# Ranking inside the attention's end: a unit's statistics, root and norm placed ahead of the gate and sends of the unit before it

### What does this kernel compute?

```python
x = x + attn_a(layernorm(x))     # 16 heads of 8, causal softmax
x = x + ffn(layernorm(x))        # latent attention, then one of four experts per token
x = x + attn_b(layernorm(x))     # state-space mixer
x = x + ffn(layernorm(x))

# ffn:
x = x + mla_attention(rmsnorm(x, norm1_w), ...)
x = x + moe(rmsnorm(x, norm2_w), ...)

def moe(x, gate_w, gate_b, W1, b1, W2, b2):
    logits = x @ gate_w.T + gate_b
    top = jnp.argmax(logits, axis=-1)
    onehot = jax.nn.one_hot(top, N_EXPERTS, dtype=x.dtype)
    h = jax.nn.relu(jnp.einsum('btd,ehd->bteh', x, W1) + b1)
    y = jnp.einsum('bteh,edh->bted', h, W2) + b2
    return jnp.einsum('bted,bte->btd', y, onehot)
```

### What was edited?

Unit `u` now begins at slot `5u` instead of `5u + 5` (the eighth unit still at 41.5), and its steps are spread over nine slots instead of five, so that neighbouring units overlap: the statistics of unit `u+1` come at slot 5 of unit `u`, its root at 6.5, both ahead of unit `u`'s gate (7.5) and of its rank, place and sends (9); unit `u+1`'s norm comes at 10.4, after them. The rows of zeros at the head of each expert's region in DRAM (four DMAs of 257 KB each, once) are issued by the sync engine when the first end of attention begins, and no longer after it.

```diff
-        ROUTE_FIRST, ROUTE_UNIT = 5, 5
+        ROUTE_FIRST, ROUTE_UNIT = 0, 5
...
             for c in range(NB - 1, NB + (3 if layer == 0 else 4)):
+                if layer == 1 and c == NB and eng is nc.sync:
+                    sp_e_pads(eng)
                 slot(None, c)
...
-        def sp_e_pads(sp, f):
-            if f > 0:
-                return
+        def sp_e_pads(sp):
             for e in range(NE):
                 sp.dma_start(rows_dram[e * REGION:e * REGION + TR, :].rearrange("(t p) c -> p t c", p=P),
                              W["c_pad"][:, :].unsqueeze(1).broadcast_to([P, 2, RW])).then_inc(S["r_pads"], 16)
...
-        ROUTE_AT = {"stats": 0, "rstd": 0, "src": 1, "norm": 2, "T": 2, "hT": 2, "gate": 3.5, "route": 3.5, "sums": 3.5,
-                    "rank": 5, "place": 5, "send": 5}
+        ROUTE_AT = {"stats": 0, "rstd": 1.5, "src": 2, "norm": 5.4, "T": 6, "hT": 6, "gate": 7.5, "route": 7.5, "sums": 7.5,
+                    "rank": 9, "place": 9, "send": 9}
...
-        sp_e_part = (nothing, sp_t_part, sp_e_pads, sp_t_back)
+        sp_e_part = (nothing, sp_t_part, nothing, sp_t_back)
```

### What did one profiled run look like?

One profiled execution on the slowest core, in us unless ns is written; L12 is line 12 of the kernel. 1 busy time (PEld: TensorE's weight loads), 2 busy tenths in 40 slices (PEclk: granted clock), 3 DMA queues, 4 the chain that ended last, 5 costly groups with the idle time before them and its releaser, 6 DMA issues. The chain is left out here.

```text
span 1643.3 us, 36688 instructions
## 1 busy us (share of the span) xinstructions
PE 1344.9 (82%) x11318; PEld 978.4 (60%) x11318; DVE 993.4 (60%) x2725; ACT 728.7 (44%) x1638; POOL 501.4 (31%) x1023
## 2 busy tenths in 40 slices
PE   2788888999999997663895889856999999755497
PEld 1455566667777775443684666644677777534386
DVE  1666666678888885323234888845788888422232
ACT  1255545545555553220562666631455555221263
POOL 4111111122332332223243333342323322232244
PEclk9699999999999996555897999985899999556599
DMA  7444444432332331001322000002223323100221
GB/s 211 110 122 119 118 116 118 121 99 85 92 102 83 93 96 54 27 26 58 99 74 61 1 1 0 0 0 77 80 85 95 96 83 99 36 32 26 78 80 44
DMA packets 120004, 123.14 MB, mean 75 GB/s; under 512 B 44470, under 2 KB 100663, under 8 KB 119756
## 3 DMA queue, kind: packets, MB, share of 16 engines
q1 hardware_dynamic: 84796, 101.55, 21.7%
q0 software_dynamic: 5504, 12.63, 2.2%
q10 hardware_dynamic: 29584, 7.47, 2.1%
HBM read 81.58 MB, written 39.62 MB: 74 GB/s over the span
## 5 line engine op out<-in xcount | busy, mean ns | idle before, releaser
L635 ACT ACTIVATE PR<-bank 128x512 f32<-128x512 f32 x576 | 338.1, 595 | 320.9 <-PE bank L737 163.5
L459 DVE TENSOR_REDUCE NM<-bank 128x2 f32<-128x512 f32 x384 | 256.7, 685 | 60.1 <-PE bank L737 58.2
L733 PE MATMUL bank<-w_c_masks,w_c_identb 128*128 128x256 bf16 x768 | 224.4, 292 | 32.9 <-DMA k_tile<-k_dram 27.7
L801 PE MATMUL bank<-PR,VP 128*32 128x256 f32 (+1 forms) x3072 | 183.2, 361 | 0.0
L462 DVE TENSOR_REDUCE NM<-bank 128x4 f32<-128x512 f32 x192 | 132.0, 688 | 67.5 <-PE bank L743 67.3
L740 PE MATMUL bank<-w_c_masks,w_c_identb 128*128 128x512 bf16 x384 | 158.7, 413 | 12.1 <-ACT PR L635 6.5
L737 PE MATMUL bank<-k_tile,q_tile 72*128 72x256 bf16 x768 | 160.0, 292 | 0.0
L737 PE MATMUL bank<-q_tile,k_tile 75*128 75x256 bf16 x768 | 158.9, 290 | 0.0
L801 PEld LDWEIGHTS bank<-PR,VP 128*32 128x32 f32 x3072 | 85.3, 116 | 84.9 <-issue 51.6
L540 POOL TENSOR_TENSOR parts<-rest,parts 128x256 bf16<-128x256 f32 x96 | 64.5, 672 | 229.4 <-DVE parts L444 229.4
L733 PEld LDWEIGHTS bank<-w_c_masks,w_c_identb 128*128 128x128 bf16 x768 | 80.1, 104 | 71.0 <-issue 36.6
(11 more groups left out here) (226 smaller groups left out, 2672.7 us busy)
## 6 DMA issues: line engine op xcount, KB each, us to landing
q_tile<-q_dram SPq DMA_DIRECT2D x96, 288.0 KB
k_tile<-k_dram SPq DMA_DIRECT2D x288, 96.0 KB
row_tile<-rows_dram SPq DMA_DIRECT2D x38, 257.0 KB, 2.9
q_dram<-parts SPq DMA_DIRECT2D x144, 64.0 KB, 2.0
k_dram<-parts SPq DMA_DIRECT2D x144, 64.0 KB, 2.6
a_dram<-QKVG ACTq DMA_DIRECT2D x16, 384.0 KB, 4.7
RT<-a_dram SPq DMA_DIRECT2D x48, 128.0 KB, 2.7
w_e_w<-e_w SPq DMA_DIRECT2D x1, 2048.0 KB, 8.0
```

The source lines that it names most:

```text
L459: dve.tensor_reduce(NM[:, b.m, h:h + 3:2, 1], src[:, :].rearrange("p (h k) -> p h k", h=2), AX.X, ALU.max, negate=True).then_inc(S["score_ ...
L635: act.activation(PR[:, u % PR_RING, :], bank[ST_BANK[u % 2]][:, :], ACT.Exp, scale=SCALE).then_inc(S["exps_done"], 1)
L733: pe.matmul(dst[:, :].rearrange("p (h t) -> p h t", h=2)[:, :, full * P:(full + 1) * P], identb[:, :], mask[:, 0:2, :], start=True, stop=F ...
L801: mm = pe.matmul(bank[YACC_BANK][rows, end - cols:end], VP[b.m][:, place:place + V_WIDTH], PR[:, v % PR_RING, at:at + cols], start=(q == 0 ...
```

### What were the times without the change?

| | before |
|---|---|
| median of 3 runs | 1643.11 us (1633.09 to 1650.09) |
| profiled execution, its own time | 1645.09 us |
| span of the profiled execution | 1643.3 us |
| TensorE matmul busy | 1344.9 us (82%) |
| VectorE busy | 993.4 us (60%) |
| ScalarE busy | 728.7 us (44%) |
| GpSimd busy | 501.4 us (31%) |
| mean granted TensorE clock, as a share of full speed | 0.86 |

### What was predicted before the run?

The prediction took a unit's chain, not any engine, to bound both attention ends, the next root waiting behind GpSimd's sends. Gains of 88 - 20 + 17 = 85 us gave 1558 us, range 1518 to 1596 us.

### What happened to the run time?

Faster: a run takes 5.3% less time than it did.

| | before | after |
|---|---|---|
| median | 1643.52 us (1633.09 to 1650.09, 4 runs) | 1554.72 us (1552.73 to 1558.15, 4 runs) |
| ratio of the times | | 0.9467, 95% interval 0.9415 to 0.952 |
| span of the profiled execution | 1643.3 us | 1552.4 us |
| TensorE matmul busy | 1344.9 us | 1329.0 us |
| mean granted TensorE clock | 0.86 | 0.878 |

The kernel became faster by 5.3%; the profiled spans differ by 90.9 us. Lines of the changed kernel are two higher than before in this part: the norm is L1100, the transposition L1116, the sends L1196.

The account below looks back on a forecast made before the run.

Parts of the forecast that it names:

- The wait removed: Both attention ends: of TensorE's 104.0 us idle before transpositions about 88 us goes; two eighth-unit waits of some 8 us stay.
- The new waits: Both attention ends: TensorE meets gate, choice and rank sooner one behind another, 1 to 2 us for 14 units, 20 us lost.
- The clock: Attention ends at half speed: if closer work lifts TensorE's clock in part of them, 15 to 40 us return, 17 counted.
- The other rival: Attention ends: clock stays at half speed, first units cannot go much under 15.5 us of TensorE work, gain nearer 55 us.
- The zero rows: Their 1 MB moves into a stretch with DMA share 0.05, formerly behind the last unit's chain; given nothing.
- The way to a slower kernel: Earlier statistics and norms on VectorE delay last batch's score maxima, chain bound gate to place: near 1662 us; slower over 1%: 0.03.

### Why was the prediction right, and which of its terms were mis-sized?

The forecast was 1558 us (1518 to 1596), as a sum of 88 us of wait removed, 20 us of new waits, 17 us given back by the clock, and nothing for the zero rows. Measured were 1554.72 us.

- **The main cause** is the place of the root in GpSimd's order. Before, GpSimd sent a unit's four parts and only then computed the next unit's root; VectorE's norm and TensorE's transposition waited for it, with attention matmuls queued behind the transposition. After the change 1.2 us pass from the end of a place to the next norm where 8.1 us passed, and the two ends together shrank from 333.33 to 238.12 us. Moving statistics and root alone ahead of the preceding unit's rank, place and sends took a kernel with the old order from 1650.68 to 1569.43 us. With transposition, gate and rank at the new slots but the old order of root and sends, nothing was gained (1.0038 of the time before), and with the root alone put back behind the sends the changed kernel took 1653.45 us.
- **The wait removed** was forecast as 88 of 104.0 us, leaving two waits of 8 us for the eighth unit of each end. TensorE's idle time before the transpositions fell by 77.1 us, to 26.9 us. This term was a little too large: the other fourteen units kept 15.9 us, which the forecast put at nothing, while the two eighth units' waits fell from 7.8 to 5.5 us each, which it had let stand. The list of waits of TensorE in the changed kernel's first end (engine, line <- releaser: us, times, longest; L1116 is the transposition, released by the norm L1100, and L1172 the rank, released by the choice L1150):

```profile
PE bank L1116 <- DVE row_tile L1100: 13.7, 5, 5.5
PE bank L1172 <- DVE OH L1150: 5.2, 5, 1.3
```

  The longest, 5.5 us, is the eighth unit's; the other four, of the first three units and the sixth, make 8.2 us.
- **The new waits** were forecast at 20 us, 1 to 2 us for each of 14 units, as TensorE would meet gate, choice and rank sooner one behind another; this term was three times too large. TensorE's other idle time in the ends grew by 6.4 us (idle time in the ends fell by 70.7 us, before the transpositions by 77.1 us), of which 4.9 us stand before the rank (7.1 us before, 12.0 us after). Gate and rank kept their distance of 1.5 slots; that could have been read from the table of steps. Nor do most of the 4.9 us come from the overlap of units: the kernel with the old order and gate and rank at the new slots waited 10.6 us there (the rank's row of that kernel: count | busy, mean ns | idle time before, releaser):

```profile
L1172 PE MATMUL bank<-OH,w_c_upto 128*128 128x16 f32 x32 | 8.7, 352 | 10.6 <-DVE OH L1150 10.6
```

- **The clock** was forecast to give back 17 us (of 15 to 40), if closer work lifts it. The same matmuls took 24.6 us less in the ends, where the granted clock rose from 0.58 and 0.61 to 0.70 and 0.71 of full speed. Closer work is one way to that: moving statistics and root alone ahead of the place and sends shortened the two ends from 336.00 to 252.44 us and their matmuls from 211.71 to 189.95 us. It is not the only one: in the changed kernel with the root alone put back behind the sends the ends were as long as before the change (338.22 us) and TensorE idled 20.3 us more in them, and yet the matmuls took 191.60 us, 15.4 us less than before the change. How much of the 24.6 us came with the wait removed, and how much with the new order of the steps, which the forecast did not name, stays open. Both ends as windows (as above: us, busy of PE, PEld, DVE, ACT, POOL with counts, granted clock, DMA share, GB/s), in order for the old order at the new slots, for statistics and root alone moved ahead, and for the root alone put back:

```profile
615.32:783.09 167.77, 105.98 (x708) 76.85 (x705) 64.15 (x264) 35.42 (x68) 50.45 (x77) 0.57 0.14 42
1382.65:1550.88 168.23, 105.73 (x714) 76.56 (x713) 65.21 (x269) 35.50 (x68) 50.95 (x80) 0.58 0.11 38
...
617.09:740.49 123.40, 91.38 (x708) 66.84 (x705) 63.99 (x264) 35.24 (x68) 51.73 (x77) 0.69 0.19 58
1340.08:1469.12 129.04, 98.57 (x714) 72.33 (x713) 65.17 (x269) 35.26 (x68) 52.41 (x80) 0.65 0.15 49
...
616.17:784.83 168.66, 95.44 (x708) 69.96 (x705) 63.76 (x264) 35.22 (x68) 50.20 (x77) 0.63 0.14 43
1381.75:1551.31 169.56, 96.16 (x714) 70.09 (x713) 64.69 (x269) 35.39 (x68) 50.72 (x80) 0.64 0.12 38
```

  Outside the ends the changed kernel's matmuls took 8.6 us more; no part of the change acts there, and the granted clock from the start to the first end was 0.91 in this execution, 0.94 before the change and 0.92 to 0.94 in the profiled executions of the four other kernels, so this differs between executions. In all TensorE's busy time fell by 15.9 us; that this is close to 17 is luck.
- **The other rival**, a clock that stays at half speed, units that need their 15.5 us of TensorE work, and a gain nearer to 55 us, did not come: in the first end the units' sends began 12.5 us apart after (640.16 to 702.76 us for five steps), 19.3 us apart before (645.74 to 741.99).
- **The zero rows**: with their issue put back alone the kernel took 1557.04 us, a ratio to the kernel before of 0.9496 against 0.9467 with it moved, inside both intervals. They had lain within the last unit's chain already: before the change they were issued from 760.8 to 762.3 us and landed at most 6.2 us later, and the last send ended at 781.95 us.
- **The way to a slower kernel** that the forecast named, statistics and norms holding up the last batch's score maxima on VectorE and through them the attention, showed only at its start: in the first end the first of these twelve maxima began at 633.03 us (630.47 before), but the last at 664.36 us (677.06 before). The 1662 us for this way have no sum behind them.

In the profiled executions the parts are -77.1 us before the transpositions, +6.4 us of other idle time (what the first leaves of the change in idle time), -24.6 us of busy time in the ends and +4.3 us outside them, together -91.0 us for a difference of 90.9 us. Against the forecast's 85 us the wait removed fell short by 10.9 us and the time outside the ends by 4.3 us, while the new waits came out 13.6 us and the clock 7.6 us better. The main mechanism was right; that the sum came so near is in part luck, as these errors cancel to 6 us.

### What carries over to other kernels?

When the chain of waits runs through an engine that is busy only a third of the time, look at what stands ahead of the link in that engine's order: here a root of 2.2 us stood behind 4.9 us of sends for which no engine waits in the trace of this stretch (the experts read the rows later). Put the producers of the next round ahead of such output work, and see that what the producer overwrites does not make another engine wait in turn. The idle time that the costly-groups row shows before the blocked instruction, here 104.0 us, was a bound on what came back of it, 77.1 us; 11.0 of the remaining 26.9 us lay at the units that kept their old start, the rest at units for which a shorter wait was left. Look in the table of steps before adding new waits: where the distance between two steps did not shrink, as here from gate to rank, they came to little.

### What did the runs show of the hardware?

An indirect send of 128 rows held GpSimd for 0.96 us in the median (at most 1.36 us) and the next of a unit followed 0.30 us later, so four of them kept its next operation back from 1453.52 to 1458.45 us before the change; the median from issue to landing was 2.7 us. The Trainium skill, in "Perfetto Trace Analysis", section "DMA Instruction — SWDGE (GPSIMD)", says that such an instruction's end in the profile is the end of making its descriptors, not of moving the data; the trace agrees, with 0.96 us on the engine against 2.7 us to landing.

TensorE's granted clock went up with a closer order of the same work: TensorE was busy 62% of the two ends before (207.00 of 333.33 us) at a granted 0.58 and 0.61, and 77% after (182.44 of 238.12 us) at 0.70 and 0.71, somewhere between its levels of 1.2 and 2.4 GHz in the mean. So 70.7 us less idle time came with 24.6 us less busy time, about a third more; with statistics and root alone moved ahead it was 61.8 and 21.8 us. The Trainium skill, in "TensorE: Matmul & The Clock Gate", Part 1, says that the throttled state is the default and that activity releases it; the direction agrees with these rows. But idle time alone does not tell the mean clock of a stretch: with the root alone put back behind the sends TensorE was busy 57% of the ends (191.60 of 338.22 us), less than before the change, at a higher clock of 0.63 and 0.64. What in the order of the steps lifted it there, no run shows.
